# Experts of a routed feed-forward layer: gate and up products in three fp32r passes of split operands in place of one fp32 product

**Profiler page.** How to read it: one execution, slowest core, us unless ns; L and a number is a source line. 1 busy time by engine, 2 the same in 40 slices (tenths; PEclk the granted TensorE clock), 3 DMA queues, 4 the chain that set the end, 5 groups by cost and what they waited for, 6 DMA issues and landing times. The chain is left out here.

```text
span 1684.9 us, 43237 instructions
## 1 busy us (share of the span) xinstructions
PE 1641.4 (97%) x13974; PEld 1428.6 (85%) x13974; DVE 1116.6 (66%) x2446; ACT 999.9 (59%) x2549; POOL 911.9 (54%) x1074
## 2 busy tenths in 40 slices
PE   7999999999999999999999999999999899997998
PEld 6888888888889898989888888888887788884987
DVE  6776667676766777676667676777666588883222
ACT  5656666666666666656565656565665577772221
POOL 6827364645546373728182828273735477785233
PEclk9999999999999999999999999999999999998999
DMA  5414241322323131414150414142422256663792
GB/s 193 120 54 111 63 107 60 100 79 81 92 67 104 56 107 52 122 37 122 39 138 26 137 28 131 53 107 62 125 60 76 75 170 181 197 183 124 225 331 71
DMA packets 133401, 179.62 MB, mean 107 GB/s; under 512 B 30728, under 2 KB 74508, under 8 KB 132944
## 3 DMA queue, kind: packets, MB, share of 16 engines
q1 hardware_dynamic: 128240, 165.87, 34.3%
q0 software_dynamic: 4480, 12.14, 1.9%
q10 hardware_dynamic: 608, 0.66, 0.1%
HBM read 143.11 MB, written 37.04 MB: 107 GB/s over the span
## 5 line engine op out<-in xcount | busy, mean ns | idle before, releaser
L393 POOL TENSOR_TENSOR prob<-prob,rinv 128x512 f32<-128x512 f32 x224 | 229.5, 1045 | 452.0 <-DVE rinv L624 451.9
L740 PE MATMUL s_bank<-ct,qu 128*128 128x258 f32 x3072 | 424.3, 287 | 3.8 <-ACT prob L497 1.9
L740 PEld LDWEIGHTS s_bank<-ct,qu 128*128 128x128 f32 x3072 | 391.1, 189 | 25.5 <-ACT prob L497 14.3
L740 PE MATMUL u_bank<-pt,cs 128*128 128x512 f32 x1536 | 378.7, 395 | 0.2 <-ACT pt L465 0.2
L497 ACT ACTIVATE prob<-s_bank,negmax 128x257 f32<-128x257 f32 x512 | 241.6, 474 | 223.3 <-DVE negmax L620 213.5
L740 PEld LDWEIGHTS u_bank<-pt,cs 128*128 128x128 f32 x1536 | 279.6, 188 | 58.9 <-ACT pt L465 0.5
L620 DVE TENSOR_REDUCE negmax<-s_bank 128x1 f32<-128x257 f32 x512 | 204.7, 418 | 80.4 <-PE s_bank L740 80.4
L616 DVE TENSOR_SCALAR u<-u_bank,c_last_group 128x512 f32<-128x512 f32 x128 | 96.1, 751 | 182.1 <-ACT u L486 182.1
L486 ACT ACTIVATE u<-u_bank,c_last_group 128x512 f32<-128x512 f32 x128 | 88.2, 689 | 149.8 <-PE u_bank L740 149.8
L386 POOL TENSOR_TENSOR cs<-craw,cs 128x512 fp32r<-128x512 f32 x128 | 170.7, 1334 | 10.2
L596 DVE TENSOR_TENSOR pt<-pt_bank,pt 128x512 fp32r<-128x512 f32 x256 | 172.6, 679 | 0.1
(11 more groups left out here) (202 smaller groups left out, 2612.0 us busy)
## 6 DMA issues: line engine op xcount, KB each, us to landing
ct_raw<-in_ctx_t SPq DMA_DIRECT2D x128, 258.0 KB, 2.7
craw<-in_ctx SPq DMA_DIRECT2D x128, 256.0 KB, 3.5
w_expert<-in_w_ffn SPq DMA_DIRECT2D x96, 256.0 KB, 4.0
clast<-in_ctx SPq DMA_DIRECT2D x128, 128.0 KB, 3.6
buf_d<-empty_rows SPq DMA_DIRECT2D x16, 642.5 KB, 6.4
rows<-buf_d SPq DMA_DIRECT2D x32, 257.0 KB, 3.5
v_d<-v_sb SPq DMA_DIRECT2D x16, 272.0 KB, 3.9
v_bd<-v_d SPq DMA_DIRECT2D x64, 68.0 KB, 2.4
```

The costliest lines, as they stand in the source:

```text
L393: pool.tensor_tensor(half, half, rinv[:, b % 2, :].unsqueeze(2).broadcast_to([P, RT, P]), ALU.mult).then_inc(p_scaled, 1)
L740: mm = pe.matmul(out, w, m, start=first and i == 0, stop=last and i == len(terms) - 1)
```

**Timings so far.**

| | us |
|---|---|
| median of 3 runs | 1687.9 (1687.77 to 1688.58) |
| the profiled execution | 1686.82, span 1684.9 |
| experts' stage, from the first load of its rows to the end | 1552.3 to 1684.9 |
| busy from 1560 to 1680: PE / PEld | 116.07 / 104.85 of 120 |
| the same: DVE / ACT / POOL | 34.64 / 27.36 / 38.88 of 120 |
| granted TensorE clock from 1560 to 1680 | 1.00 |

**Reference program.**

```python
buf = buf[:E * C].reshape(E, C, H)          # E = 32, C = 160, H = F = 256
g = jnp.einsum('ech,ehf->ecf', buf, w_gate)
u = jnp.einsum('ech,ehf->ecf', buf, w_up)
y = jnp.einsum('ecf,efh->ech', jax.nn.silu(g) * u, w_down)
out_tok = y.reshape(E * C, H)[jnp.clip(slot, 0, E * C - 1)]
out_tok = jnp.where(accepted[:, None], out_tok * gate[:, None], 0.0)
return (xt + out_tok).reshape(B, S, H)
```

**Change tried.** ScalarE copies an expert's gate and up weights to fp32r tiles (`w_hi`, three experts deep). GpSimd subtracts that copy from the gate weights and VectorE from the up weights; the differences are written as fp32r over the weights they come from. ScalarE's copy of the turned rows becomes fp32r, and VectorE subtracts it from PSUM into `bt_lo`. TensorE forms each product as high x high, high rows x low weights and low rows x high weights, in fp32r: 24 matmuls of 128x128 weights and 160 columns per expert. The down product stays fp32. In self-attention and in the experts' stage some semaphores are merged into one, with the same order of work. `PASSES` is `((0, 0), (0, 1), (1, 0))` and `fp` reads a tile as fp32.

```diff
@@ -1588,7 +1588,7 @@
                      ).then_inc(we_in[e // EG % (NW // EG)], 16)
 
 
-def experts(nc, ins, scratch, w, w_in, ident, out):
+def experts(nc, ins, scratch, w, w_lo, w_in, ident, out):
 
 
     with ExitStack() as ctx:
@@ -1603,9 +1603,14 @@
         GROUPS = EXPERTS // EG
         rows = sb("rows", [P, NR, RW])
         rest = sb("rows_rest", [P, 2, RW])
-        bt = sb("bt", [P, NB2, KC, CAP])
+
+        NH = 3
+        w_hi = sb("w_expert_high", [P, NH, 2, KC, D], F32R)
+        bt = sb("bt", [P, NB2, KC, CAP], F32R)
+        bt_lo = sb("bt_low", [P, NB2, KC, CAP], F32R)
         gated = sb("gated", [P, 4, KC, CAP])
         act_t = sb("act_t", [P, NB2, KC, CAP])
+
         y = sb("y", [P, NY, D])
         idx = sb("idx", [P, NY, 1], I32)
         bank = [ctx.enter_context(nc.psum_tensor(f"ebank{i}", [P, 512], F32)) for i in range(8)]
@@ -1613,8 +1618,9 @@
         r_in = [sem(f"rows_in{s}") for s in range(NR)]
         t_in = [sem(f"rest_in{s}") for s in range(2)]
         y_out = [sem(f"y_out{s}") for s in range(NY)]
-        bt_full, bt_ok, gu_full, gate_ok, act_ok, y_full, y_ok, idx_ok = (
-            sem(n) for n in ("bt_full", "bt_ok", "gu_full", "gated_ok", "act_ok", "y_full", "y_ok", "idx_ok"))
+        w_high, gate_low, up_low, bt_low = (sem(n) for n in ("w_high", "gate_low", "up_low", "bt_low_ok"))
+        bt_full, bt_ok, gu_full, gate_ok, act_ok, y_full, y_ok = (
+            sem(n) for n in ("bt_full", "bt_ok", "gu_full", "gated_ok", "act_ok", "y_full", "y_ok"))
         block = ctx.enter_context(nc.Block())
         out_rows = out.rearrange("b s d -> (b s) d")
         buf = scratch["buf"].rearrange("(e r) d -> e r d", r=CAP)
@@ -1634,15 +1640,13 @@
         def _(sp):
             def load_rest(i):
                 if i >= 2:
-                    sp.wait_ge(y_ok, rest_of(i - 2) + 1)
-                    sp.wait_ge(idx_ok, rest_of(i - 2) + 1)
+                    sp.wait_ge(y_ok, 2 * rest_of(i - 2) + 2)
                 for k in range(EG):
                     sp.dma_start(rest[k * REST:(k + 1) * REST, i % 2, :], buf[i * EG + k, P:CAP, :]).then_inc(t_in[i % 2], 16)
 
             def load_rows(e):
                 if e >= NR:
-                    sp.wait_ge(y_ok, tile_of(e - NR) + 1)
-                    sp.wait_ge(idx_ok, tile_of(e - NR) + 1)
+                    sp.wait_ge(y_ok, 2 * tile_of(e - NR) + 2)
                 sp.dma_start(rows[:, e % NR, :], buf[e, 0:P, :]).then_inc(r_in[e % NR], 16)
 
             for e in range(EXPERTS):
@@ -1663,12 +1667,19 @@
         def _(pool):
             def scatter(n):
                 s = n % NY
-                pool.wait_ge(idx_ok, n + 1)
-                pool.wait_ge(y_ok, n + 1)
+                pool.wait_ge(y_ok, 2 * n + 2)
                 pool.indirect_dma_start(out=out_rows, out_offset=bass.IndirectOffsetOnAxis(ap=idx[:, s, :], axis=0),
                                         in_=y[:, s, :], in_offset=None, bounds_check=T - 1, oob_is_err=False).then_inc(y_out[s], 16)
 
+            def low_gate(e):
+                pool.wait_ge(w_high, e + 1)
+                pool.tensor_tensor(w_lo[:, e % NW, 0], w[:, e % NW, 0], fp(w_hi[:, e % NH, 0]), ALU.subtract).then_inc(gate_low, 1)
+
+            for e in range(3):
+                low_gate(e)
             for e in range(EXPERTS):
+                if e + 3 < EXPERTS:
+                    low_gate(e + 3)
                 scatter(tile_of(e))
                 if e % EG == EG - 1:
                     scatter(rest_of(e // EG))
@@ -1690,6 +1701,12 @@
                     nc.scalar.activation(bt[:, s:s + EG, :, P:CAP],
                                          bt_b[e % 2][:, KC * P:2 * KC * P].rearrange("p (c k n) -> p k c n", c=KC, k=EG), ACT.Copy).then_inc(bt_ok, 1)
 
+            def high(e):
+                act.wait_ge(w_in[e // EG % (NW // EG)], 16 * 3 * EG * (e // NW + 1))
+                if e >= NH:
+                    act.wait_ge(gu_full, e - NH + 1)
+                nc.scalar.activation(w_hi[:, e % NH].rearrange("p n c d -> p (n c d)"), w[:, e % NW, 0:2].rearrange("p n c d -> p (n c d)"), ACT.Copy).then_inc(w_high, 1)
+
             def gate(e):
                 act.wait_ge(gu_full, e + 1)
                 if e >= 4:
@@ -1699,14 +1716,20 @@
 
             for k in range(EG):
                 nc.scalar.dma_start(rest[k * REST:(k + 1) * REST, 0, :], buf[k, P:CAP, :]).then_inc(t_in[0], 16)
+            high(0)
             copy_rows(0)
+            high(1)
             copy_rows(1)
+            high(2)
             gate(0)
             copy_rows(2)
+            high(3)
             gate(1)
             for e in range(EXPERTS):
                 if e + 3 < EXPERTS:
                     copy_rows(e + 3)
+                if e + 4 < EXPERTS:
+                    high(e + 4)
                 if e + 2 < EXPERTS:
                     gate(e + 2)
 
@@ -1723,18 +1746,39 @@
                 dve.wait_ge(loaded, count)
                 if n >= NY:
                     dve.wait_ge(y_out[n % NY], 16 * (n // NY))
-                dve.tensor_copy(idx[:, n % NY, :], row[:, TOK:RW]).then_inc(idx_ok, 1)
+                dve.tensor_copy(idx[:, n % NY, :], row[:, TOK:RW]).then_inc(y_ok, 1)
                 dve.wait_ge(y_full, n + 1)
                 dve.scalar_tensor_tensor(out=y[:, n % NY, :], in0=y_b[n % 2][:, 0:D], scalar=row[:, GATE:TOK], in1=row[:, D:2 * D],
                                          op0=ALU.mult, op1=ALU.add).then_inc(y_ok, 1)
 
+            def low_up(e):
+                dve.wait_ge(w_high, e + 1)
+                dve.tensor_tensor(w_lo[:, e % NW, 1], w[:, e % NW, 1], fp(w_hi[:, e % NH, 1]), ALU.subtract).then_inc(up_low, 1)
+
+            def low_rows(e):
+                k, s = e % EG, e % NB2
+                dve.wait_ge(bt_ok, copied(e))
+                dve.tensor_tensor(bt_lo[:, s, :, 0:P], bt_b[e % 2][:, 0:KC * P].rearrange("p (c n) -> p c n", c=KC), fp(bt[:, s, :, 0:P]), ALU.subtract).then_inc(bt_low, 1)
+                if k == 0:
+                    dve.tensor_tensor(bt_lo[:, s:s + EG, :, P:CAP], bt_b[e % 2][:, KC * P:2 * KC * P].rearrange("p (c k n) -> p k c n", c=KC, k=EG),
+                                      fp(bt[:, s:s + EG, :, P:CAP]), ALU.subtract).then_inc(bt_low, 1)
+
+            low_up(0)
+            low_rows(0)
+            low_up(1)
+            low_rows(1)
             up(0)
+            low_rows(2)
+            low_up(2)
             up(1)
             for e in range(EXPERTS):
                 finish(tile_of(e), rows[:, e % NR, :], r_in[e % NR], 16 * (e // NR + 1))
                 if e % EG == EG - 1:
                     i = e // EG
                     finish(rest_of(i), rest[:, i % 2, :], t_in[i % 2], 16 * EG * (i // 2 + 1))
+                if e + 3 < EXPERTS:
+                    low_rows(e + 3)
+                    low_up(e + 3)
                 if e + 2 < EXPERTS:
                     up(e + 2)
 
@@ -1744,7 +1788,7 @@
                 i, k = e // EG, e % EG
                 pe.wait_ge(r_in[e % NR], 16 * (e // NR + 1))
                 if e >= 2:
-                    pe.wait_ge(bt_ok, copied(e - 2))
+                    pe.wait_ge(bt_low, copied(e - 2))
                 for c in range(KC):
                     mm = pe.transpose(bt_b[e % 2][:, c * P:(c + 1) * P], rows[:, e % NR, c:D:KC], ident[:, :])
                 if k == 0:
@@ -1755,28 +1799,30 @@
 
             def gate_up(e):
                 i, s = e // EG, e % NB2
-                pe.wait_ge(w_in[i % (NW // EG)], 16 * 3 * EG * (e // NW + 1))
-                pe.wait_ge(bt_ok, copied(e))
+                pe.wait_ge(bt_low, copied(e))
                 if e >= 2:
                     pe.wait_ge(act_ok, e - 1)
-                for n, b in ((0, g_b), (1, u_b)):
+                for n, b, split in ((0, g_b, gate_low), (1, u_b, up_low)):
+                    pe.wait_ge(split, e + 1)
                     for f in range(KC):
-                        for c in range(KC):
-                            mm = pe.matmul(b[e % 2][:, f * CAP:(f + 1) * CAP], w[:, e % NW, n, c, f:D:KC], bt[:, s, c, :], start=(c == 0), stop=(c == KC - 1))
+                        for m, (x, y) in enumerate(PASSES):
+                            for c in range(KC):
+                                mm = pe.matmul(b[e % 2][:, f * CAP:(f + 1) * CAP], (w_hi[:, e % NH], w_lo[:, e % NW])[y][:, n, c, f:D:KC], (bt, bt_lo)[x][:, s, c, :],
+                                               start=(m == c == 0), stop=(m == len(PASSES) - 1 and c == KC - 1))
                 mm.then_inc(gu_full, 1)
 
             def down(e):
                 n = tile_of(e)
                 pe.wait_ge(act_ok, e + 1)
                 if n >= 2:
-                    pe.wait_ge(y_ok, n - 1)
+                    pe.wait_ge(y_ok, 2 * n - 2)
                 for f in range(KC):
                     mm = pe.matmul(y_b[n % 2][:, 0:D], act_t[:, e % NB2, f, 0:P], w[:, e % NW, 2, f, :], start=(f == 0), stop=(f == KC - 1))
                 mm.then_inc(y_full, 1)
 
```

(37 more changed lines are left out.)

**Estimate beforehand.** The prediction took TensorE to bound the experts' stage. From 1687.9 us it added 14 for the gate and up products and 1.5 for the start, giving 1703.5, and predicted 1704 us, with a range of 1697 to 1713.

**Outcome.** Run time went up by 1.4%.

The changed kernel takes 1711.26 us (median of 4, 1709.2 to 1712.37) against 1687.84 us before (1687.2 to 1688.58): 23.4 us slower, a ratio of 1.0142 with a 95% interval of 1.013 to 1.0154. The profiled execution has a span of 1708.8 us, 23.9 us more than before.

A forecast was written before the change was run, and what follows sets the result against it.

The forecast's parts named there:

- TensorE bounds the stage: Experts' stage: TensorE busy 116 of 120 us, so gate and up product time changes the end one for one.
- The weight load sets the pace: Gate and up products: 24 fp32r matmuls 110 ns apart, 2.64 us per expert, 0.44 us more; +14 us over 32 experts.
- The start costs 1 to 2 us: First gate and up product: waits for its rows' low parts and runs longer at the low clock, +1 to 2 us.
- The down product is as before: Experts' down product: expected to be unchanged, as is the end.
- The splits stay off the path: Splitting on GpSimd, VectorE and ScalarE per expert: all under 2.7 us of a turn growing from 3.3 to 3.7 us.
- The rival that the pace goes by columns: Gate and up: loads hide behind 160 columns, 24 x 70 ns, 0.5 us less per expert, about 1673 us; no chance given.
- several cycles per column: Gate and up: fp32r with so few columns runs at several cycles per column, time above 1800 us; chance 0.06.

**Why the time came out where it did.**

The main cause of the 23.4 us is the pace of the gate and up products. Per expert 24 fp32r matmuls of 160 columns, each with 128x128 weights of its own, stand in the place of 16 fp32 instructions. They are 117 ns apart, because of their weight loads; the old ones were 137 ns apart, because of their columns. 2.80 us against 2.18 us, 32 times, is 19.7 us. With the low passes cut from 160 to 128 columns the 24 matmuls still took 2.79 us, and with neighbouring in place of every second weight column they took 2.65 us. The first says that the columns do not count at this width, the second that the load does. In the fp32 kernel the second edit changed nothing: 2.18 us either way.

The steps of the prediction, one by one:

- TensorE bounds the stage, so its products change the end one for one: right. From 1573 to 1697 us TensorE was busy all of the time, and with all subtractions of low parts taken out the kernel took 1711.55 us against 1711.26.
- The weight load sets the pace of the 24 fp32r matmuls at 110 ns, +14 us: right in its mechanism, 7 ns short in its size. The 110 ns came from fp32r matmuls of 32 columns in self-attention, whose weights are neighbouring columns; the experts' weights are every second column of a tile. With neighbouring columns it was 110 ns, and the predicted 2.64 us per expert were 2.65. The term measured 19.7 us, and 4.8 of the difference is the stride. The access pattern stood in the diff (`f:D:KC`), and the records of the kernel before hinted at it: their weight loads took 196 ns in the median for the experts and 192 for the 32-column matmuls. In the Trainium skill, TensorE: Matmul & The Clock Gate, section LDWEIGHTS (loading the stationary operand), a load takes its number of columns over 1.2 in ns, an estimate of 107 ns for 128. The trace agrees for neighbouring columns (110 ns between matmuls), not for every second one (117).
- The start costs 1 to 2 us, for the wait for the low rows and a longer first product at the low clock: too little. The wait cost 0.9 us. The slow clock cost 6.4 us instead of 1.5, because it lasted 13.6 us instead of 3.4 and took in the first three experts and not the first product alone. With the waits ahead filled with dense products the clock stayed at 1.00 and the kernel took 1704.68 us.
- The down product is as before: not quite. It took 0.90 us per expert instead of 0.87, +1.0 us in 32. It stayed at 0.90 us without the subtractions and with neighbouring weight columns; why it rose is not shown.
- The splits stay off the path: right. GpSimd's subtraction took 1.33 us, VectorE's 0.68, ScalarE's copy 1.06, in turns of about 4.3 us.
- The rival that the pace goes by columns, 24 x 70 ns and about 1673 us, did not happen, nor did several cycles per column and more than 1800 us: 32 columns more or less changed nothing.

So the direction and the range held, the range of 1697 to 1713 with 1.7 us to spare, and the centre, 1704 us, was 7 us low. The missed sizes are about +5.6 us for the pace, +4.4 us for the start and +1.0 us for the down product. They are partly set off by what the prediction did not speak of: in the profiled execution the stage began 1.4 us earlier, which is chance, and 0.8 us of waits for rows went. 0.5 us of the sum stay unexplained.

**What to carry to other kernels.**

An fp32 product split in three single passes pays only where the moving columns cover enough of the weight load. At 160 columns an fp32 instruction took 137 ns and an fp32r one 110 to 117, so three for two was a loss, though by columns alone it would have been a gain. Self-attention, in the kernel before, has fp32r matmuls of 256 columns with neighbouring weights:

```profile
1482.17 0.40 PE L1424 MATMUL bank<-xt,w_self_lo 128*128 128x256 f32 x2
1482.40 0.41 PE L1424 MATMUL bank<-xt_lo,w_self_hi 128*128 128x256 f32 x2
```

Twenty of them start within 2.36 us, 118 ns apart, where an fp32 instruction of 256 columns in the down product took 215. Three for two would there be 354 against 430 ns, a gain by this estimate; no run tried it.

When a pace is borrowed from another stage, compare the access pattern of the weights as well as the shape. Look at the granted clock where a stage begins after a wait: how long a slow stretch lasts differed with what ran in it, and filling the wait was worth 6 us here.

**What was not expected of the hardware.**

- Loading every second fp32r column costs about 6 ns per 128x128 load in the pace of the matmuls at full clock (2.80 against 2.65 us for 24). It costs nothing at half clock (5.04 us for 24 with either layout), and nothing where an fp32 matmul hides the load (2.18 us for 16 either way). In the Trainium skill, SBUF — State Buffer, in the note on "cachelines" of section Door 1: The DMA port swizzle, fp32 may be strided up to 4 elements for free. Here a stride of 2 was not free on the weight side.
- After a fall of the clock TensorE was back at full clock in 3.4 and 6.8 us with fp32 products (two profiles) and in 13.6 to 17.1 us with fp32r ones (four profiles), also when VectorE and GpSimd had nothing to split. With two dense fp32 products put between the first two experts it took 10.2 us. Why is not shown.
